# Values computed with positions on partitions, spread over block diagonals by DMA, and a turned context read from memory

**Profiler page.** One profiled execution on the slowest core, in us unless ns is written; L12 is line 12 of the kernel. 1 busy time (PEld: TensorE's weight loads), 2 busy tenths in 40 slices (PEclk: granted clock), 3 DMA queues, 4 the chain that ended last, 5 costly groups with the idle time before them and its releaser, 6 DMA issues.

```text
span 1691.2 us, 34490 instructions
## 1 busy us (share of the span) xinstructions
PE 1498.9 (89%) x13552; PEld 917.1 (54%) x13552; DVE 846.9 (50%) x1797; ACT 769.4 (45%) x1727; POOL 450.5 (27%) x539
## 2 busy tenths in 40 slices
PE   6668888888888888783999999999999999999995
PEld 3334444344444444332666666666666676766763
DVE  2367888787888888765455113132131221312302
ACT  1448888787888888774452120211212112022110
POOL 1166555555454555430121000000000000000000
PEclk9789999999999999896999999999999999999998
DMA  9211111111111100202662201102011010110101
GB/s 351 77 63 39 52 51 52 52 51 52 48 47 39 68 29 27 87 16 76 192 211 71 75 1 37 37 0 74 0 37 37 0 62 12 37 37 0 51 1 38
DMA packets 36957, 96.77 MB, mean 57 GB/s; under 512 B 4848, under 2 KB 13808, under 8 KB 36848
## 3 DMA queue, kind: packets, MB, share of 16 engines
q1 hardware_dynamic: 29072, 73.51, 12.9%
q10 hardware_dynamic: 7776, 21.70, 3.3%
HBM read 76.32 MB, written 18.87 MB: 56 GB/s over the span
## 4 chain that ended last, share of the span: by engine, by line
PE 50%; DVE 1%; ACT 1%; issue 1%; DMA 0%; POOLq 0%; POOL 0%; DVEq 0%; SPq 0%
PE ub L1338 25%; PE yb L1355 24%; PE xbank L1298 1%; PE lb L1318 1%; DVE xT L1174 0%; ACT hT L1117 0%; DVE st L1142 0%; ACT hf L1113 0%; ACT rl L1109 0%; DMA x_tiles<-x_scratch 0%; PE lb L1327 0%; DMA inv_up_or_beta<-in_up_w 0%; DVE hT L1214 0%; POOLq L902 0%; DVE x3o L1159 0%
## 5 line engine op out<-in xcount | busy, mean ns | idle before, releaser
L1214 DVE TENSOR_TENSOR hT<-hf,hT 128x512 bf16<-128x512 f32 x80 | 59.6, 745 | 539.8 <-ACT hT L1117 539.8
L473 ACT ACTIVATE vbd<-tbank 32x128 f32<-32x128 f32 x1024 | 273.9, 268 | 60.0 <-PE tbank L778 36.9
L1338 PE MATMUL ub<-xT,up_hi 128*128 128x256 bf16 x2048 | 254.9, 273 | 0.0
L1355 PE MATMUL yb<-down_hi,hT 128*128 128x512 bf16 x1024 | 254.4, 379 | 0.0
L1109 ACT ACTIVATE rl<-ub 128x512 f32<-128x512 f32 x64 | 38.1, 595 | 451.9 <-PE ub L1338 451.9
L1338 PEld LDWEIGHTS ub<-xT,up_hi 128*128 128x128 bf16 x2048 | 200.4, 98 | 36.8
L373 POOL TENSOR_SCALAR kz<-kp,headmask 128x528 f32<-128x528 f32 (+1 forms) x256 | 193.9, 777 | 0.0
L1355 PEld LDWEIGHTS yb<-down_hi,hT 128*128 128x128 bf16 x1024 | 99.0, 98 | 103.8
L1338 PE MATMUL ub<-xT,up_lo 128*128 128x256 bf16 x1024 | 132.7, 273 | 0.0
L1355 PE MATMUL yb<-down_lo,hT 128*128 128x512 bf16 x512 | 131.4, 379 | 0.0
L1117 ACT ACTIVATE hT<-hf 128x512 bf16<-128x512 f32 x80 | 50.3, 629 | 164.4 <-DVE hf L1206 161.9
(11 more groups left out here) (197 smaller groups left out, 2469.4 us busy)
## 6 DMA issues: line engine op xcount, KB each, us to landing
x_tiles<-x_scratch SPq DMA_DIRECT2D x32, 512.0 KB, 3.3
x_tiles<-in_x SPq DMA_DIRECT2D x16, 512.0 KB, 4.5
ctxa<-in_ctx SPq DMA_DIRECT2D x16, 512.0 KB, 5.5
ctxc<-in_ctx SPq DMA_DIRECT2D x16, 512.0 KB, 3.6
x_scratch<-x3o ACTq DMA_DIRECT2D x16, 512.0 KB, 2.8
out<-x_tiles ACTq DMA_DIRECT2D x16, 512.0 KB, 2.6
inv_up_or_beta<-in_up_w SPq DMA_DIRECT2D x6, 512.0 KB, 3.6
inv_gate_or_gamma<-in_down_w SPq DMA_DIRECT2D x6, 512.0 KB, 4.8
```

The source lines that it names most:

```text
L473: act.activation(vbd[j % 2][k][r, u, :, 0:HD], vwin[r, P * k:P * k + P].rearrange("p (h d) -> p h d", d=HD), ACT.Copy).then_inc(S["vbd_rea ...
L1214: dve.tensor_tensor(hT[s][:, 1, :], hf[:], hT[s][:, 0, :], ALU.subtract).then_inc(S["hid_lo"], 1)
L1338: ins = pe.matmul(ub[:, c % 2, W2 * b:W2 * b + W2], w[wa][:, k, c0 + P * b:c0 + P * b + P], xT[xa][:, k, :], start=(q == 0 and k == 0), st ...
L1355: ins = pe.matmul(yb[:, j, HALF * h:HALF * h + HALF], hT[c % 2][:, xa, W2 * b + P * j:W2 * b + P * j + P], w[wa][:, k0 + b, HALF * h:HALF ...
```

**Old kernel.**

| | us |
|---|---|
| time, median of 3 (1697.54 to 1703.27) | 1697.72 |
| the profiled execution's own time | 1693.01 |
| its span in the profile | 1691.2 |
| busy over the span: TensorE / VectorE / ScalarE / GpSimd | 1498.9 / 846.9 / 769.4 / 450.5 |
| copy of 512 KB into `ctxc`, issue to landing, median | 3.6 |

**Task.**

```python
x = x + tanh(g_xattn[0]) * cross_attention(ctx, ctx, layernorm(x))       # sim = ctx . xn, softmax, times ctx
x = x + tanh(g_ffn[0]) * quantised_ffn(layernorm(x))
x = x + tanh(g_xattn[1]) * windowed(layernorm(x), ctx, Wq, ..., bo)      # below
x = x + tanh(g_ffn[1]) * ffn_with_experts(x)                             # the second half of the kernel

def windowed(x, cond, Wq, bq, Wk, bk, Wv, bv, Wo, bo):   # x, cond: (16, 128 channels, 1024 positions)
    q = Wq @ x + bq; k = Wk @ cond + bk; v = Wv @ cond + bv
    k, v = pad(k, 8 left, 7 right), pad(v, 8 left, 7 right)      # zeros beside the positions
    idx = arange(1024)[:, None] + arange(16)[None, :]            # each position sees a window of 16
    dots = einsum('bhdt,bhdtw->bhtw', q, k[:, :, idx]) * 16 ** -0.5     # 8 heads of 16 channels
    out = einsum('bhtw,bhdtw->bhdt', softmax(dots), v[:, :, idx])
    return Wo @ out + bo
```

**Change tried.** Values are projected with the context as the stationary operand, so that positions come out on partitions, eight blocks of 128 into `vt` with a column of ones beside each head's 16; the padded context `ctxc` has 8 zero columns ahead and 24 behind. The bias of the values is moved to the output's bias, and a matmul of `padsel` writes its negative at the padded positions. SyncE's DMA queue spreads `vt` over the block diagonals, eight copies for each pair of blocks, into `vbd` (double-buffered by pairs). The turned context for the first layer is read from memory, laid out so on the host, in place of eight transposes and a copy.

```diff
-            vbd = [[sb(f"vbd{p}{k}", [P, 4, HEADS, HD + 1]) for k in range(2)] for p in range(2)]
+            vt = sb("vt", [P, NB + 1, HEADS, HD + 1])
+            vbd = [sb(f"vbd{q}", [P, 2, 2, 4, HEADS, HD + 1]) for q in range(2)]
+            bvn, padsel = sb("bvn", [P, P]), sb("padsel", [P, P + SUB])
+            ctxc = sb("ctxc", [P, UC])
-            vp = sb("vp", [P, UV])
...
+            prod, xsi, qi, xn2 = uact, gact, inter, xs[1]
...
             @block.sync
+                def turned_in(t):
+                    sp.dma_start(ctxT[:], ctxT_in[t].rearrange("(k p) c -> p k c", p=P)).then_inc(S["ctxT_in"], 16)
...
+                    for m in range(NB // 2):
+                        if C:
+                            if isinstance(i, int) and (c == 0 or m == 3):
+                                sp.wait_ge(S["vt_ready"], 3 * c + (3 if m == 3 else 2))
+                            if positive(c * NB + 2 * m - 2):
+                                sp.wait_ge(S["pv_done"], c * NB + 2 * m - (1 if m == 0 else 2))
+                            for k in range(2):
+                                for u in range(4):
+                                    frm, ahead = (u + k) % 4, (u + k) // 4
+                                    sp.dma_start(vbd[m % 2][SUB * u:SUB * u + SUB, :, k, u, :, :],
+                                                 vt[SUB * frm:SUB * frm + SUB, 2 * m + ahead:2 * m + ahead + 2, :, :]) \
+                                        .then_inc(S[f"vbd{m % 2}_in"], 16)
+                        if m == 1 and live(a + 1, T):
+                            sp.wait_ge(S["sim_done"], a + 1)
+                            turned_in(a + 1)
...
             @block.scalar
-                            act.wait_ge(S["vT_done"], t * NB + j + 1)
-                            if positive(t * NB + j - 1):
-                                act.wait_ge(S["pv_done"], t * NB + j - 1)
-                            for k in range(2):
-                                for u in range(4):
-                                    r = slice(32 * u, 32 * u + 32)
-                                    act.activation(vbd[j % 2][k][r, u, :, 0:HD],
-                                                   vwin[r, P * k:P * k + P].rearrange("p (h d) -> p h d", d=HD),
-                                                   ACT.Copy).then_inc(S["vbd_ready"], 1)
...
-                            act.activation(vp[:, PAD:PAD + D], big0[:], ACT.Identity, bias=bvc[:]) \
...
-                            act.activation(ctxT[:].rearrange("p k n -> p (k n)"), big1[:], ACT.Copy) \
...
+                        if C and s == 0:
+                            act.wait_ge(S["v_done"], 3 * c + 3)
+                            act.activation(vt[0:SUB, NB, :, 0:HD], vbank[0:SUB, 0:P].rearrange("p (h d) -> p h d", d=HD),
+                                           ACT.Copy).then_inc(S["vt_ready"], 1)
...
+                        if DD and s in (6, 7):
+                            n = s - 6
+                            act.wait_ge(S["v_done"], 3 * d + n + 1)
+                            if C:
+                                for q in range(2):
+                                    act.wait_ge(S[f"vbd{q}_in"], 128 * (2 * c + 1 + n))
+                            act.activation(vt[:, 4 * n:4 * n + 4, :, 0:HD],
+                                           vbank.rearrange("p (j h d) -> p j h d", j=4, d=HD), ACT.Copy) \
+                                .then_inc(S["vt_ready"], 1)
...
             @block.tensor
-                            for k in range(2):
-                                ins = pe.transpose(vwin[:, P * k:P * k + P],
-                                                   vp[:, P * j + 32 * k:P * j + 32 * k + P], ident[:])
-                            ins.then_inc(S["vT_done"], 1)
...
-                            project(big0, wv, ctxc).then_inc(S["v_done"], 1)
+                            pe.wait_ge(S["vt_ready"], 3 * c + 2)
+                            pe.matmul(vbank[0:SUB, 0:P], padsel[:, P:P + SUB], bvn[:], start=True, stop=False)
+                            pe.matmul(vbank[0:SUB, 0:P], ctxc[:, D:D + SUB], wv[:], start=False, stop=True) \
+                                .then_inc(S["v_done"], 1)
...
-                            transposes(big1, ctxa[p], KD, ident).then_inc(S["ctxT_done"], 1)
...
+                        if DD and s in (6, 7):
+                            n = s - 6
+                            if n:
+                                pe.wait_ge(S["vt_ready"], 3 * d + 1)
+                            elif B:
+                                pe.wait_ge(S["qT_copied"], 2 * b + 2)
...
+                            for j in range(4):
+                                o = P * (4 * n + j)
+                                if n + j == 0:
+                                    pe.matmul(vbank[:, 0:P], padsel[:, 0:P], bvn[:], start=True, stop=False)
+                                ins = pe.matmul(vbank[:, P * j:P * j + P], ctxc[:, o:o + P], wv[:], start=(n + j > 0),
+                                                stop=True)
+                            ins.then_inc(S["v_done"], 1)
...
-                            pe.wait_ge(S["vbd_ready"], 8 * (n + 1))
+                            pe.wait_ge(S[f"vbd{j // 2 % 2}_in"], 128 * (2 * t + j // 4 + 1))
```

More of the change, by code:

```diff
@@ L82, in live, with flamingo @@
     return not isinstance(t, int) or 0 <= t < tiles
-def flamingo(nc, x, ctx_in, g_xattn, g_ffn, gate_t, s_gate, up_t, s_up, down_t, s_down, inv_gate, inv_up,
+def flamingo(nc, x, ctx_in, ctxT_in, g_xattn, g_ffn, gate_t, s_gate, up_t, s_up, down_t, s_down, inv_gate, inv_up,
              inv_inter, wq_t, bq, wk_t, bk, wv_t, bv, wo_t, bo, router_w, up_w, down_w, fc1_w, fc2_w,
-             expert_w, ln_gamma, ln_beta, ident_in, band_in, heads_in, product_dram, x3_dram, out):
+             expert_w, ln_gamma, ln_beta, ident_in, band_in, heads_in, pads_in, product_dram, x3_dram, out):
     T, _, D = x.shape
@@ L95, in flamingo @@
     KH = D // 2 + WINDOW
-    UV = D + 2 * PAD + 32
+    UC = D + SUB
     with ExitStack() as outer:
@@ L154, in flamingo @@
                 pbanks = tmp.enter_context(nc.psum_tensor("pbanks", [P, KL, D], F32))
-                consts_in, staged, tanh_ready, cleared = (sem(n) for n in ("consts_in", "staged", "tanh_ready", "cleared"))
+                consts_in, staged, tanh_ready, wo_ready = (sem(n) for n in ("consts_in", "staged", "tanh_ready", "wo_ready"))
+                bo_done = sem("bo_done")
                 x_in, ctxa_in = [sem("x_in0"), sem("x_in1")], [sem("ctxa_in0"), sem("ctxa_in1")]
@@ L166, in flamingo @@
                          (wq[:], wq_t), (wk[:], wk_t), (wv[:], wv_t), (wo[:], wo_t),
-                         (bqc[:], col(bq)), (bkc[:], col(bk)), (bvc[:], col(bv)), (boc[:], col(bo)),
+                         (bqc[:], col(bq)), (bkc[:], col(bk)), (bvc[:], col(bv[1])), (bvn[:], row(bv[0])), (padsel[:], pads_in), (boc[:], col(bo)),
                          (gates[:, 0:2], row(g_xattn)), (gates[:, 2:4], row(g_ffn))]
@@ L191, in _ @@
                     pool.memset(kp[:], 0.0)
-                    pool.memset(vp[:], 0.0)
+                    pool.memset(ctxc[:], 0.0)
                     for p in range(2):
                         pool.memset(probs[p][:], 0.0)
-                        for k in range(2):
-                            pool.memset(vbd[p][k][:], 0.0).then_inc(cleared, 1)
+                        pool.memset(vbd[p][:], 0.0)
+                    pool.memset(vt[:], 1.0)
                 @block.scalar
@@ L214, in _ @@
                                     pbanks[:, 2:4, :].rearrange("p a b -> p (a b)")).then_inc(expertT_copied, 1)
-                    dve.wait_ge(cleared, 4)
-                    for p in range(2):
-                        for k in range(2):
-                            for s in range(4):
-                                dve.memset(vbd[p][k][32 * s:32 * s + 32, s, :, HD:HD + 1], 1.0)
                     for n, (dst, src, w) in enumerate(big):
@@ L227, in _ @@
                     dve.tensor_scalar(wsu[:], wsu[:], 0.5, None, ALU.mult)
-                    dve.tensor_scalar(wo[:], wo[:], gates[:, 1:2], None, ALU.mult)
-                    dve.tensor_scalar(boc[:], boc[:], gates[:, 1:2], None, ALU.mult)
+                    dve.tensor_scalar(wo[:], wo[:], gates[:, 1:2], None, ALU.mult).then_inc(wo_ready, 1)
                     dve.tensor_scalar(bqc[:], bqc[:], HD ** -0.5, None, ALU.mult)
+                    dve.tensor_scalar(bvn[:], bvn[:], -1.0, None, ALU.mult)
+                    dve.wait_ge(bo_done, 1)
+                    dve.scalar_tensor_tensor(boc[:], boc[:], gates[:, 1:2], pbanks[:, 0, 0:1], ALU.mult, ALU.add)
                 @block.tensor
@@ L248, in _ @@
                         ins.then_inc(product_done, 1)
+                    pe.wait_ge(wo_ready, 1)
+                    pe.wait_ge(product_copied, 1)
+                    pe.matmul(pbanks[:, 0, 0:1], wo[:], bvc[:], start=True, stop=True).then_inc(bo_done, 1)
```

(90 more changed lines are left out.)

26 lines of the change are left out of this document (5 added, 21 removed).

**After the run.** New time over old: 0.9704, so faster.

| | before | after |
|---|---|---|
| time, median of 4, us | 1698.33 | 1649.64 (1645.64 to 1651.72) |
| ratio, 95% interval | | 0.9704 (0.9687 to 0.9720) |
| span of the profiled execution, us | 1691.2 | 1645.8 |
| ScalarE / VectorE / TensorE busy over the span, us | 769.4 / 846.9 / 1498.9 | 482.8 / 842.4 / 1471.2 |

The account below looks back on a forecast made before the run. No engine alone bounds the first half before; VectorE's work, 37 us a tile, becomes the floor. About 4.7 us back in each of 16 tiles, 75 us, and nothing in the second half give 1,622 us, range 1,588 to 1,662.

Parts of the forecast that it names:

- TensorE stood behind ScalarE's copies, and VectorE behind TensorE.: First half: most of VectorE's idle time is two waits on TensorE, 5.5 us a tile; TensorE in turn waited for ScalarE's copies.
- 4.7 us of each tile come back, 75 us.: First half: of VectorE's 7.4 us idle a tile, about 4.7 us is won in each of 16 tiles, 75 us.
- VectorE's work becomes the floor.: First half: VectorE's work stays at 37 us a tile and becomes the limit after the change.
- TensorE loses 3.6 us a tile of transposes.: First half: TensorE no longer transposes the values, 16.3 us in 4.5 tiles, 3.6 us a tile.
- The narrower projections: First half, TensorE: eight narrower projections cost about what two wide ones did.
- The copies of turned context: First half, ScalarE: copies of padded values and turned context are removed, together some 2 us more beside the block copies.
- Eight copies take 4.5 us to issue and land some 3 us later, under the two blocks that they have.: First half, SyncE's queue: 32 small copies a tile; each eight stay hidden under two blocks, 10 us.
- Nothing in the second half.: Second half: no gain expected, since the chain of waits there is matmuls.
- The strongest way to the other side: First half, SyncE's queue: issues of 1.7 us make 54 us a tile, kernel near 1,850 us; slower had chance 0.06.

**Why the prediction was right, and where its sizes were off.**

The forecast was 1,622 us, 1,588 to 1,662, faster; measured were 1,649.6. The direction and the mechanism were right, and the gain was 49 us instead of 76. Numbers in 15 tiles below are from the first half's steady part, which took 623.8 us before and 571.4 after.

**The main cause.** Before, ScalarE made 64 small copies a tile, 17.2 us, out of a bank that TensorE filled and could not use again until they were done. With that time alone given back to the changed kernel (56 idle copies of 307 ns, for which nobody waits), the 15 tiles rose from 571.4 to 585.2 us. With the time and TensorE's waits for the copies, they rose to 625.8, and the kernel before had 623.8. So the copies, by their time on ScalarE and by the waits for them, cost the 52 us that the change won there. How the 52 us divide is open. The copies' time alone gave back a quarter, with ScalarE still 13.5 us less busy than in the kernel before (502.2 and 515.7). An eighth idle copy a block made the 15 tiles 39.5 us longer for 35.2 us more of ScalarE's work; at that rate, which is an estimate, ScalarE's whole old load would have given back about half. The waits without the load were not run.

**"TensorE stood behind ScalarE's copies, and VectorE behind TensorE."** Right. TensorE's waits for the copies, 63.0 us in 15 tiles, are gone, and VectorE's wait for PV fell from 46.0 to 19.4 us. TensorE's whole idle time fell by 31.6 us only (96.8 to 65.2): it now stands 35.1 us until VectorE has emptied the one PV bank, where it stood 18.8.

**"4.7 us of each tile come back, 75 us."** This is the term that was mis-sized: the tile became 3.5 us shorter. The forecast took two waits of VectorE for TensorE from 200 us of the trace, 3.2 us a tile for PV and 2.2 for scores, and counted nearly all of them as won. Of the wait for PV 1.8 us a tile went. The wait for scores did not go: it was 15.7 us in 15 tiles and is 14.0. In those 200 us it had been two long waits and no more, and the kernel after has three; VectorE's wait from 300 to 500 us, before, then after:

```profile
DVE top L595 <- PE sbank L750: 9.9, 2, 5.5
```

```profile
DVE top L618 <- PE sbank L773: 12.8, 3, 4.4
```

Each follows an idle time of TensorE for which the profile shows no releaser; one of the kernel before, then one of the kernel after:

```profile
325.62 0.68 PE L778 MATMUL tbank<-ident,vp 128*128 128x128 f32 x2 [3.48 <-issue]
...
331.32 0.55 DVE L595 TENSOR_REDUCE top<-sbank 128x8 f32<-128x376 f32 x1 [5.54 <-PE sbank L750]
```

```profile
390.49 0.63 PE L789 MATMUL tbank<-bvn,padsel 128*32 128x128 f32 x2 [4.36 <-issue]
...
393.45 0.55 DVE L618 TENSOR_REDUCE top<-sbank 128x8 f32<-128x376 f32 x1 [4.42 <-PE sbank L773]
```

There are three such idle times in the 15 tiles, 10.0 us together before and 12.9 after; the change left them, and what makes them is open. VectorE's idle time lost 3.4 us a tile in all; 1.5 of it came from two waits that the forecast gave no price: that for ScalarE's rounding in the quantised layer (15.7 to 0.5 us) and that for the output projection (10.1 to 2.9). That the total came near is thus in part luck.

**"VectorE's work becomes the floor."** Half right: with one more transposition a block on VectorE, which made it 40.1 us busier, the 15 tiles took 19.7 us more. It still waits 60 of 571 us.

**"TensorE loses 3.6 us a tile of transposes."** It does, 51.9 us in 15 tiles. The narrower projections cost what the wide ones did (31.7 and 31.5 us), but small matmuls for the bias and for the positions behind the last block, which the forecast left out, add 18.7. No run shows that the lost transposes are worth something by themselves. With 19.0 us of matmuls added to those tiles they took no longer (570.1 us), at a granted clock of 0.98 instead of 0.94; and load and waits came to the old length without the transposes, which leaves little for them as far as these waits are like the old ones.

**"The copies of turned context" as part of the gain.** Nothing: with the context turned on the chip again, the kernel took 1643.9 us.

**"Eight copies take 4.5 us to issue and land some 3 us later, under the two blocks that they have."** Nearly: an issue took 0.597 us (median of 512), eight about 5.3, and they landed after 1.9. In the 15 tiles the bulk is hidden. ScalarE's copy into `vt` waits 37.6 us for them, in time that it has to spare. In the drain they are not hidden: PV waits 8.7 us for them, and the next weights stand behind them in the queue.

**"Nothing in the second half."** From the last copy of the keys to the end the kernel took 7.6 us longer, nearly all of it at the turn from one half to the other, where the two things just named stand. That was left out; no run isolates it.

**The strongest way to the other side**, issues of 1.7 us each, did not come about; 32 issues took some 20 us of a tile of 38.

**What to carry to other kernels.**

Where two engines hand one buffer to and fro, look at the waits of both: they show the coupling, which neither's busy share does. They are not the gain (63.0 and 34.9 us here, for 52.4 won). The gain is what the third engine no longer waits for, so ask of each of its waits whether the change ends it, and look whether a wait in a short window is a steady one or a rare long one. Before crediting a removed piece of work, give it back alone, at exactly its old size; here 14% more of it turned the loss of a third of the gain into the loss of all of it. When copies move to a DMA queue, look at the last tile and at what stands behind them in that queue.

**What the runs showed of the hardware that was not expected.**

**ScalarE's load has a cliff in this kernel.** On ScalarE, 9.8 us of idle copies a tile cost 1.4 us of the kernel's time, which is within the noise, 17.2 cost 16.7, and 19.6 cost 51.0.

**TensorE's clock after an idle time.** The timeline of TensorE in the kernel after (start, us, what, idle time before it):

```profile
390.49 0.63 PE L789 MATMUL tbank<-bvn,padsel 128*32 128x128 f32 x2 [4.36 <-issue]
390.91 0.64 PE L790 MATMUL tbank<-wv,ctxc 128*32 128x128 f32 x2
391.47 0.49 PE L769 MATMUL sbank<-band,identb 128*128 128x376 bf16 x1
391.90 1.48 PE L773 MATMUL sbank<-kz,qsb 128*32 128x376 f32 x8
...
694.48 0.84 PE L773 MATMUL sbank<-kz,qsb 128*32 128x376 f32 x8
```

and the window of the first four of these rows, with the granted clock behind the busy times:

```profile
390.49:393.30 2.81, 2.81 (x13) 0.83 (x13) 0.00 (x0) 0.00 (x0) 2.81 (x5) 0.50 0.29 36
```

After 4.36 us of nothing, the eight score matmuls take 1.48 us where they take 0.84 elsewhere in the same trace, and the granted clock is 0.50: the array runs at the lower of its levels, 1.2 instead of 2.4 GHz. The Trainium skill's "TensorE: Matmul & The Clock Gate", section "What's actually happening", says that the throttled state is the default and activity releases it; the row agrees. Over the 15 tiles the granted clock fell from 0.98 to 0.94 with the change. A score matmul took 504 ns before and 542 after, one of the first layer's scores 283 and 334; the two kinds together cost TensorE 15.9 us more. What part of the missing gain this is, no run isolates. In the run with one more matmul a block the clock stood at 0.98 and a score matmul took 518 ns: the added matmuls may have paid for themselves in that way, which is not shown.

**Issue time was the larger part of the small copies.** Eight copies of 34 KB hold SyncE's queue for 5.28 us, 0.66 each, where copies of 64 KB had held ScalarE's for 0.46 to 0.69 each before, and a copy lands 1.9 us after its issue (median). The timeline of that queue in the kernel after:

```profile
410.51 5.28 SPq L362 DMA_DIRECT2D vbd<-vt  x8
```

The Trainium skill's "DMA: Bandwidth & Descriptors", section "Issuing engines are not separate DMA queues", says that issuing from several engines saves only the sequencer's issue time, "usually small relative to the DMA itself". Here it is not small, and the measurement decides.
